# Reciprocal roots as a logarithm and an exponential on ScalarE, with stores split by rows, small inputs loaded in another order and a new order of the work

### Which function is being tuned?

```python
h = patches(x) @ W.T + b; h = concatenate([h, txt], axis=1)      # 32 x 816 x 64
h = h + attention(layernorm(h))        # one head of 64, softmax over 816 keys
h = h + moe(layernorm(h))              # router 64-32-6, top 2 of 6 experts, each 64-64-64-64
def layernorm(x): return (x - mean(x)) / sqrt(var(x) + 1e-5)
def moe(f):
    p = softmax(relu(f @ r1 + rb1) @ r2 + rb2); w = softmax(top2(p))
    return sum over the top 2 of w * (relu(relu(f @ w1 + b1) @ w2 + b2) @ w3 + b3)
```

### What does the change do?

The reciprocal roots of both norms move from GpSimd (one power) to ScalarE (a logarithm and an exponential with scale -0.5). The token bias and the text are loaded before the identity, and SyncE issues the load of the query weights once the text has landed. Image 0's diagonal is made in four pieces in place of three. Every store is issued as rows 0 to 95 and rows 96 to 101. The small copies of the last keys' rows (cut_last) move from VectorE to ScalarE. The order of instructions on all engines and the list of PSUM banks are new; image 0 has two waking products fewer.

```diff
-MAX_TILES = [(range(0, 4), range(4, 6), range(6, NT))] + [(range(0, 5), range(5, NT))] * (IMAGES - 1)
+MAX_TILES = [(range(0, 3), range(3, 4), range(4, 6), range(6, NT))] + [(range(0, 5), range(5, NT))] * (IMAGES - 1)
+STORED_ROWS = (slice(0, 96), slice(96, ROWS))
...
+            sp.wait_ge(text_loaded, 16)
             sp.dma_start(query_pack[:, :], query_in).then_inc(query_loaded, 16)
...
-                sp.dma_start(out[b][:, cols], h1[:, b, cols]).then_inc(stored, 16)
+                for rows in STORED_ROWS:
+                    sp.dma_start(out[b][rows, cols], h1[rows, b, cols]).then_inc(stored, 16)
...
             share_store(2)
+            share_load(2, 0)
             store(0, 0)
-            share_load(2, 0)
             share_load(2, 1)
             share_load(2, 2)
+            store(1, 0)
             store(3, 0)
-            store(1, 0)
             store(2, 0)
             store(3, 1)
...
         def _(pool):
...
-            root1(0, 0)
-            root1(0, 1)
             lift(0)
             subtract1(1, 0)
-            root1(1, 0)
+            add_bias(2, 0)
+            diagonal(0, 0)
+            diagonal(0, 1)
             norm1(1, 0)
...
         def _(pe):
...
             embed(0, 0)
             embed(0, 1)
             wake(0, 0)
-            prepare_turned(0)
             wake(0, 1)
             wake(0, 2)
             wake(0, 3)
             wake(0, 4)
+            prepare_turned(0)
             embed(1, 0)
-            wake(0, 5)
             norm1_turned(0, 0)
             prepare_score(0)
+            norm1_turned(0, 1)
+            prepare_first(0)
+            query(0)
...
-            back(2, 0)
             back(3, 1)
+            back(2, 0)
...
         def _(act):
             act.dma_start(embed_w[:, :], embed_in).then_inc(embed_loaded, 16)
-            act.dma_start(early[:, :], early_in).then_inc(early_loaded, 16)
+            bias_columns = columns(EARLY, "token_bias")
+            act.dma_start(token_bias[0:SEEN], early_in[0:SEEN, bias_columns]).then_inc(bias_loaded, 16)
             act.dma_start(h1[SEEN:ROWS, :, :], text_in).then_inc(text_loaded, 16)
+            act.dma_start(ident, early_in[:, columns(EARLY, "ident")]).then_inc(ident_loaded, 16)
...
+            def root(b, k, p=0):
+
+                act.wait_ge(var_ready[k][b], p + 1)
+                values, into = (tokens_of(x[k][:, b, :], b, k, p) for x in (var, rstd))
+                act.activation(into, values, ACT.Ln).then_inc(logs_made[k][b % 2], 1)
+                act.wait_ge(logs_made[k][b % 2], b // 2 * len(PARTS[b % 2] if k == 1 else WHOLE[b]) + p + 1)
+                act.activation(into, into, ACT.Exp, scale=-0.5).then_inc(rstd_ready[k][b], 1)
...
         def _(dve):
...
-            dve.wait_ge(early_loaded, 16)
+            dve.wait_ge(bias_loaded, 16)
...
+            subtract1(0, 1)
             variance1(0, 0)
-            subtract1(0, 1)
             variance1(0, 1)
             norm1(0, 0)
+            norm1(0, 1)
             add_bias(1, 0)
-            norm1(0, 1)
             total1(1, 0)
```

More of the change, by code:

```diff
@@ L96 @@
     (0, ("wake", 4), 7, 1),
-    (1, ("embed", 0), 0, 1),
+    (0, ("turned",), 0, 1),
+    (1, ("embed", 0), 1, 1),
+    (0, ("norm1", 0), 0, 1),
+    (0, ("score_w",), 2, 1),
+    (0, ("norm1", 1), 3, 1),
+    (0, ("first_w",), 4, 1),
+    (0, ("query",), 0, 2),
     (0, ("wake", 5), 7, 1),
-    (0, ("norm1", 0), 3, 1),
-    (0, ("score_w",), 4, 1),
     (0, ("wake", 6), 7, 1),
-    (0, ("norm1", 1), 0, 1),
-    (0, ("wake", 7), 7, 1),
-    (0, ("query",), 4, 2),
-    (3, ("embed", 0), 6, 1),
@@ L106 @@
[L106 to L119, removed]
+    (0, ("scores", 0), 2, 2),
+    (2, ("embed", 0), 5, 1),
+    (0, ("scores", 1), 2, 2),
@@ L120 @@
+    (0, ("scores", 2), 4, 2),
+    (3, ("embed", 0), 6, 1),
+    (0, ("scores", 3), 2, 2),
+    (0, ("scores", 4), 4, 2),
+    (0, ("wake", 7), 7, 1),
+    (0, ("scores", 5), 2, 2),
+    (0, ("shift", 0), 0, 1),
+    (0, ("scores", 6), 4, 2),
+    (1, ("norm1", 0), 0, 1),
     (0, ("scores_t", 0), 2, 2),
-    (0, ("shift", 1), 5, 1),
+    (0, ("scores_t", 1), 4, 2),
+    (1, ("query",), 2, 2),
+    (0, ("shift", 1), 1, 1),
+    (0, ("scores_t", 2), 4, 2),
     (1, ("scores", 0), 6, 2),
-    (0, ("scores_t", 1), 2, 2),
@@ L124 @@
[L124 to L135, removed]
+    (0, ("scores_t", 3), 0, 2),
+    (1, ("scores", 1), 4, 2),
+    (0, ("scores_t", 4), 6, 2),
+    (1, ("scores", 2), 0, 2),
@@ L136 @@
+    (0, ("scores_t", 5), 4, 2),
+    (1, ("scores", 3), 6, 2),
+    (0, ("blend",), 0, 1),
+    (1, ("scores", 4), 4, 2),
+    (1, ("scores", 5), 6, 2),
+    (2, ("norm1", 0), 1, 1),
     (1, ("scores", 6), 4, 2),
-    (0, ("scores_t", 6), 6, 1),
-    (1, ("shift", 0), 0, 1),
+    (2, ("query",), 6, 2),
+    (0, ("scores_t", 6), 1, 1),
+    (1, ("shift", 0), 2, 1),
     (2, ("scores", 0), 4, 2),
-    (1, ("shift", 1), 1, 1),
-    (2, ("scores", 1), 4, 2),
-    (2, ("scores", 2), 0, 2),
+    (2, ("scores", 1), 1, 2),
@@ L143 @@
+    (1, ("shift", 1), 3, 1),
+    (2, ("scores", 2), 4, 2),
+    (3, ("norm1", 0), 1, 1),
+    (2, ("scores", 3), 2, 2),
     (1, ("scores_t", 0), 4, 2),
-    (3, ("norm1", 0), 6, 1),
-    (1, ("scores_t", 1), 0, 2),
-    (2, ("scores", 3), 4, 2),
     (2, ("scores", 4), 0, 2),
[L148 to L151, removed]
-    (1, ("scores_t", 4), 6, 2),
-    (3, ("query",), 0, 2),
-    (2, ("shift", 0), 2, 1),
-    (1, ("scores_t", 5), 4, 2),
@@ L173 @@
[L173 to L176, removed]
+    (1, ("scores_t", 1), 2, 2),
+    (2, ("scores", 5), 4, 2),
+    (3, ("query",), 0, 2),
+    (2, ("scores", 6), 2, 2),
+    (0, ("attn",), 4, 2),
+    (1, ("scores_t", 2), 2, 2),
+    (2, ("shift", 0), 6, 1),
+    (3, ("scores", 0), 4, 2),
+    (2, ("shift", 1), 7, 1),
+    (1, ("scores_t", 3), 2, 2),
+    (2, ("scores_t", 0), 6, 2),
+    (3, ("scores", 1), 4, 2),
+    (2, ("scores_t", 1), 2, 2),
@@ new lines @@
+    (1, ("scores_t", 4), 6, 2),
+    (3, ("scores", 2), 4, 2),
+    (2, ("scores_t", 2), 2, 2),
+    (1, ("scores_t", 5), 6, 2),
+    (3, ("scores", 3), 4, 2),
+    (2, ("scores_t", 3), 2, 2),
+    (3, ("scores", 4), 6, 2),
+    (2, ("scores_t", 4), 4, 2),
+    (3, ("scores", 5), 2, 2),
+    (1, ("blend",), 7, 1),
+    (2, ("blend",), 6, 1),
+    (1, ("scores_t", 6), 5, 1),
+    (0, ("norm2",), 4, 1),
+    (3, ("scores", 6), 2, 2),
+    (0, ("router",), 4, 1),
+    (1, ("attn",), 2, 2),
+    (0, ("logits",), 7, 1),
@@ L177 @@
     (3, ("shift", 0), 0, 1),
-    (2, ("scores_t", 5), 2, 2),
+    (2, ("scores_t", 5), 4, 2),
+    (3, ("scores_t", 0), 2, 2),
     (3, ("shift", 1), 1, 1),
-    (3, ("scores_t", 0), 6, 2),
+    (3, ("scores_t", 1), 4, 2),
     (2, ("scores_t", 6), 0, 1),
[L182 to L187, removed]
-    (3, ("scores_t", 3), 0, 2),
-    (1, ("router",), 5, 1),
-    (0, ("hidden1", 0), 2, 2),
@@ L191 @@
-    (3, ("scores_t", 4), 6, 2),
-    (1, ("logits",), 4, 1),
-    (3, ("scores_t", 5), 0, 2),
+    (3, ("scores_t", 2), 2, 2),
+    (2, ("attn",), 4, 2),
+    (0, ("bias",), 7, 1),
+    (1, ("norm2",), 6, 1),
+    (3, ("scores_t", 3), 0, 2),
+    (3, ("scores_t", 4), 2, 2),
+    (0, ("weights",), 4, 1),
     (3, ("blend",), 5, 1),
-    (0, ("weights",), 4, 1),
+    (1, ("router",), 7, 1),
+    (1, ("logits",), 0, 1),
+    (3, ("scores_t", 5), 2, 2),
     (3, ("scores_t", 6), 4, 1),
     (2, ("norm2",), 6, 1),
-    (2, ("router",), 4, 1),
@@ L199 @@
-    (2, ("logits",), 7, 1),
-    (1, ("weights",), 0, 1),
-    (0, ("hidden2", 0), 2, 2),
[L202 to L207, removed]
+    (2, ("router",), 7, 1),
+    (2, ("logits",), 0, 1),
+    (1, ("weights",), 6, 1),
+    (0, ("expert_w",), 7, 1),
+    (3, ("attn",), 2, 2),
+    (0, ("hidden1", 0), 0, 2),
+    (1, ("hidden1", 0), 4, 2),
+    (0, ("hidden1", 1), 6, 2),
@@ L208 @@
+    (0, ("hidden2", 0), 2, 2),
+    (1, ("hidden1", 1), 0, 2),
+    (0, ("hidden1", 2), 6, 2),
     (0, ("hidden2", 1), 4, 2),
-    (2, ("hidden1", 1), 2, 2),
-    (0, ("hidden2", 2), 0, 2),
+    (2, ("hidden1", 0), 0, 2),
+    (0, ("moe",), 2, 2),
+    (0, ("hidden2", 2), 6, 2),
+    (1, ("hidden2", 0), 0, 2),
     (1, ("hidden1", 2), 4, 2),
[L212 to L234, removed]
@@ L235 @@
-    (2, ("hidden2", 2), 2, 2),
-    (3, ("hidden2", 1), 6, 2),
+    (2, ("hidden1", 1), 6, 2),
+    (3, ("norm2",), 4, 1),
+    (1, ("hidden2", 1), 6, 2),
+    (3, ("router",), 5, 1),
+    (2, ("weights",), 0, 1),
+    (0, ("back",), 2, 2),
+    (3, ("logits",), 1, 1),
+    (1, ("moe",), 4, 2),
+    (1, ("hidden2", 2), 6, 2),
+    (3, ("hidden1", 0), 0, 2),
+    (3, ("hidden1", 1), 2, 2),
+    (2, ("hidden1", 2), 6, 2),
+    (2, ("hidden2", 0), 0, 2),
+    (3, ("hidden1", 2), 2, 2),
+    (1, ("back",), 6, 2),
@@ L237 @@
+    (3, ("weights",), 5, 1),
+    (2, ("hidden2", 1), 2, 2),
+    (3, ("hidden2", 0), 0, 2),
+    (3, ("spread", 0), 4, 2),
+    (3, ("spread", 1), 6, 2),
+    (3, ("spread", 2), 2, 2),
+    (2, ("hidden2", 2), 4, 2),
+    (2, ("moe",), 6, 2),
+    (3, ("hidden2", 1), 2, 2),
```

(353 more changed lines are left out.)

78 lines of the change are left out of this document (24 added, 54 removed).

### What does the profiler show before the change?

The page is one execution under the profiler, slowest core; times in us unless marked ns, Lnnn a source line. Parts: engine busy times, 40 slices in busy tenths (PEclk is TensorE's granted clock), DMA queues, the critical chain, the costliest instruction groups (busy, mean ns, idle before and its releaser), DMA issues.

```text
span 134.3 us, 2389 instructions; the slowest of 8 cores (132.2 to 134.3 us)
## 1 busy us (share of the span) xinstructions
PE 121.0 (90%) x811; PEld 57.6 (43%) x811; DVE 87.6 (65%) x185; ACT 61.1 (45%) x117; POOL 42.9 (32%) x63
## 2 busy tenths in 40 slices
PE   6998898899899999999999989999997999999900
PEld 2664643443334454433553534445442544345500
DVE  0455598679966828871378498878739877839420
ACT  3122536971445687712357287443863246241100
POOL 6065369894490313009130764300040000000000
PEclk9999999999999999999999999999999999999975
DMA  4980220000231441000000000044894068100032
GB/s 110 161 279 26 52 66 0 5 0 0 54 72 22 108 103 38 0 0 0 5 0 0 0 0 0 6 129 104 185 260 114 8 169 232 40 0 5 8 102 79
DMA packets 10796, 8.53 MB, mean 64 GB/s; under 512 B 7788, under 2 KB 9081, under 8 KB 10780
## 3 DMA queue, kind: packets, MB, share of 16 engines
q1 hardware_dynamic: 10488, 8.14, 24.8%
q10 hardware_dynamic: 296, 0.23, 0.7%
HBM read 6.54 MB, written 1.73 MB: 62 GB/s over the span
## 4 chain that ended last, share of the span: by engine, by line
PE 61%; DVE 9%; issue 8%; DMA 7%; ACT 5%; SPq 3%; POOL 2%; DVEq 0%; POOLq 0%
PE work L915 13%; PE work L937 11%; DMA spread<-share_rows 5%; PE work L892 4%; DVE minus_max L1640 4%; PE work L1055 3%; PE work L1020 3%; ACT probs L1369 3%; PE work L1034 3%; PE work L955 2%; DMA patches<-in_patches 2%; SPq L611 2%; PE work L879 2%; PE work L811 2%; PE work L942 2%
## 5 line engine op out<-in xcount | busy, mean ns | idle before, releaser
L1640 DVE TENSOR_REDUCE minus_max<-work 128x1 f32<-128x816 f32 (+1 forms) x28 | 27.8, 1006 | 11.1 <-PE work L892 11.0
L671 POOL TENSOR_TENSOR rstd<-var,minus_half 102x8 f32<-102x8 f32 (+1 forms) x9 | 13.9, 1543 | 32.4 <-DVE var L1617 32.3
L1369 ACT ACTIVATE probs<-work 128x816 f32<-128x816 f32 x24 | 20.2, 852 | 7.2 <-PE work L915 6.8
L915 PE MATMUL work<-shifted,x 64*128 64x408 f32 x96 | 22.6, 545 | 0.9 <-ACT probs L1369 0.4
L937 PE MATMUL work<-probs,keys 128*64 128x408 f32 x96 | 20.1, 517 | 0.2 <-ACT probs L1369 0.2
L1769 DVE SCALAR_TENSOR_TENSOR scaled<-work,minus_b,spread 128x816 f32<-128x816 f32 x12 | 12.6, 1064 | 6.6 <-PE work L1055 2.8
L892 PE MATMUL work<-x_hi,query_hi 64*128 64x408 f32 x56 | 13.4, 467 | 0.6 <-ACT probs L1369 0.3
L1450 ACT ACTIVATE act<-work 128x816 f32<-128x816 f32 x12 | 9.9, 851 | 4.3 <-PE work L1020 4.3
L915 PEld LDWEIGHTS work<-shifted,x 64*128 64x128 f32 x96 | 8.0, 185 | 7.7 <-issue 6.3
L1020 PE MATMUL work<-x,expert_w 64*64 64x408 f32 x96 | 9.9, 510 | 0.3 <-DVE bias_sum L1570 0.3
L1034 PE MATMUL work<-act,late 64*64 64x408 f32 x48 | 10.1, 507 | 0.0
(11 more groups left out here) (136 smaller groups left out, 179.6 us busy)
## 6 DMA issues: line engine op xcount, KB each, us to landing
spread<-share_rows SPq DMA_DIRECT2D x18, 204.0 KB, 5.8
key_rows<-lifted_rows SPq DMA_DIRECT2D x8, 102.0 KB
keys<-key_rows SPq DMA_DIRECT2D x8, 96.0 KB
out<-h SPq DMA_DIRECT2D x3, 204.0 KB
late<-in_late SPq DMA_DIRECT2D x1, 409.5 KB, 7.8
patches<-in_patches SPq DMA_DIRECT2D x1, 392.0 KB, 7.2
last_keys<-key_rows SPq DMA_DIRECT2D x16, 6.0 KB
out<-h SPq DMA_DIRECT2D x2, 102.0 KB
```

The source lines that it names most:

```text
L671: pool.tensor_tensor(into, values, tokens_of(minus_half[:, :], b, k, p), ALU.pow).then_inc(rstd_ready[k][b], 1)
L915: mm = pe.matmul(bank(u, r)[:, 0:HALF], x1[rows, b % RING, k * P:(k + 1) * P], side(shifted[rows, b % 2, :], h), start=True, stop=True)
L1369: act.activation(probs[:, b % 2, 2 * k:2 * k + 2, h * HALF:(h + 1) * HALF], pair(u), ACT.Exp, scale=SCALE).then_inc(read[u.bank], 1)
L1640: dve.tensor_reduce(minus_max[0:n, b, t:t + 1], pair(u)[0:n], AX.XY, ALU.max, negate=True).then_inc(read[u.bank], 1)
```

### How fast was the old version?

| | |
|---|---|
| time, median of 3 runs | 137.27 us (137.14 to 137.76) |
| the profiled execution's own time | 136.11 us |
| its span, slowest core (all cores) | 134.3 us (132.2 to 134.3) |
| TensorE busy | 121.0 us, 90% |
| VectorE busy | 87.6 us, 65% |
| ScalarE busy | 61.1 us, 45% |
| GpSimd busy | 42.9 us, 32% |
| chain that ended last | TensorE 61%, VectorE 9%, issue 8%, DMA 7%, ScalarE 5%, GpSimd 2% |

### Did it help?

Slower: a run takes 13.2% more time than it did.

The changed kernel takes 154.71 us (median of 6 runs, 154.43 to 154.94), the kernel before 137.25 us. The ratio is 1.132, with a 95% interval of 1.124 to 1.140: slower by 13%. In some executions of any kernel here a core or a whole die had a lower granted clock and took some per cent longer; the ratios leave these out, the medians do not.

What follows compares the result with a forecast made beforehand. Bounds: a chain through all engines before 23 us, nearly full TensorE until 127 us, then mostly stores. 137.27 - 1.4 (front) - 0.3 (later roots) - 2.0 (tail) = 133.6 us, range 131.8 to 136.2 us.

Steps and rivals of the forecast that it cites:

- One load would serve: ScalarE's roots: one table set holds both logarithm and exponential, so one load is enough; no time charged for loads.
- the way in which every logarithm and exponential swaps the table: ScalarE's roots: eighteen loads of 1.28 us add 23 us, time about 144 us; chance of slower by over 0.5% 0.12.
- Front and shadow: Chain to image 0's and 1's first scores: about 1.4 us saved; later roots, hidden behind busy TensorE: 0.3 us saved.
- Tail: After 127 us, mostly stores: 96-row stores may spread over all 16 DMA engines, despite twice the issues; 2.0 us saved.

### Why was the prediction wrong?

The forecast was 133.6 us, faster, with a range of 131.8 to 136.2 us; the kernel takes 154.7 us. The main cause of the measured outcome is 18 loads of ScalarE's table. With them removed by one line that picks the set holding logarithm and exponential, the same kernel takes 130.7 us; so the loads cost 24.0 us and turn a gain of 6.5 us into a loss of 17.5 us. They cost twice: ScalarE holds up the others for longer, so that TensorE idles 11.5 us more, and TensorE works at a lower granted clock, so that it is busy for 12.4 us more with the same matmuls.

- **One load would serve: the step that failed.** The sum that gave 133.6 us held nothing for table loads. The forecast gave 0.12 to the way in which every logarithm and exponential swaps the table, and leaned on the Trainium skill, page "ScalarE: Activation LUTs", section "Table sets: the hidden batching unit". It says that a logarithm and then an exponential need one load, since one set has both. The trace shows 9 loads before the logarithms and 9 before the exponentials, 23.1 us of ScalarE, so as the kernel was built this does not hold; the measurement decides. With the set named by hand, the trace has a single load and the sentence is right. That a set exists which holds both functions does not mean that it is the one loaded. Which sets the 18 loads brought in, the trace does not say.
- **The price of that way, about 144 us, was too low.** It had the right number of loads, 18, and the right 1.28 us each. Of their 23 us it charged 10.4 us (144 less 133.6) and took the rest to be hidden by an engine half idle. The loads cost 24.0 us in the new order and 22.6 us in the old one. The charge for waiting was near what was seen: TensorE idled 11.5 us more. ScalarE works in order, so a root of 3.0 us holds up the norm that needs it and whatever stands behind it in the queue; one gap of 2.29 us ended with a copy that had stood behind a root. What the price left out is the clock. TensorE's busy time grew by 12.4 us for the same matmuls, and in the 20 us from 13 to 33 us its granted clock was 0.52. With six loads put into the first 30 us of the kernel with one table set, the time went from 130.7 to 141.6 us, 1.8 us per load; the later twelve cost 1.1 us each.
- **Front and shadow, 1.7 us saved (1.4 us on the chain of the first norms, 0.3 us from the later roots): too small, and only in part for the reason given.** With one table set the last addition ends at 125.8 us in place of 128.3 us, 2.5 us earlier. The forecast put most of it down to the root's 1.67 us on GpSimd against about 0.5 us on ScalarE. The price was right: with one set, a root takes 0.44 us (0.21 us a pass). But with the roots alone moved in the old order, and one set, the kernel took 138.2 us against 137.3 us: no gain. With all the rest of the change kept and the roots on GpSimd, the one run of five in which no core had a mean clock under 0.93 took 136.0 us, 1.3 us less than the kernel before. That kernel too has the shorter tail, worth 3.1 us, so the rest of it lost about 1.8 us (an estimate, from these two numbers). Both together bring 6.5 us. So the cheap root was seen to pay only with the new order. Which part of the new order makes the difference (the earlier loads, the four-piece diagonal, the copies moved to ScalarE) was not tried.
- **Tail, 2.0 us saved: measured 3.1 us** (6.0 to 2.9 us from the last addition to the end). Whole stores in the new order leave 4.5 us, so 1.6 us is the split and 1.5 us is the new order, in which the store of image 1 is issued ahead of image 3's (at 126.5 us SyncE still had four stores to issue before; in the new order with whole stores three were left at the end). This gain is there in the changed kernel as built too, whose tail is 2.9 us.

The slowest core's span in the changed kernel stands 2 to 7 us above that of the other cores (145.4 to 152.6 us). They differ in how long the half clock lasted; these are cores 0 and 7, from 24 to 32 us:

```profile
24.00:32.00 8.00, 6.53 (x34) 3.11 (x34) 5.09 (x7) 6.24 (x13) 7.05 (x12) 1.00 0.01 2
24.00:32.00 8.00, 7.63 (x26) 4.09 (x26) 5.38 (x7) 3.57 (x8) 5.51 (x9) 0.50 0.00 0
```

### What carries over to other kernels?

When a kernel gains a second ScalarE function that needs a table, count the table loads before anything else: if they alternate, name the set that holds both once, at the top. Loads on an in-order engine that feeds the chain cost here as much as they last, 24.0 us for 23.1 us, although that engine was half idle on average: part as idle time of TensorE, part through its clock, and most of all early in the kernel. A change of engine and a change of order may pay only together, so undo them one at a time before crediting either.

### What did the runs show of the hardware?

- A table load took 1.28 us in each of the 18 places, whatever ran around it, and the pass behind it began at once (a load from 8.36 to 9.64 us, the pass at 9.65 us). The two passes of a root took 0.21 us each, for 4 as for 8 elements per partition.
- TensorE's clock: after 1.87 us of work in 5 us, the granted clock was 0.52 over the next 20 us, although TensorE was busy for 17.2 of them. It also fell after a wait of 2.29 us that ended at 54.45 us: it was 0.93 from 53 to 55 us and 0.50 from 55 to 59 us, though TensorE was busy for all of these 4 us:

```profile
54.45 0.93 PE L888 MATMUL work<-x_hi,query_hi 64*128 64x408 f32 x3 [2.29 <-ACT shifted L1382]
```

```profile
53.00:55.00 2.00, 0.55 (x4) 0.58 (x5) 0.02 (x1) 1.21 (x5) 1.29 (x2) 0.93 0.38 84
55.00:59.00 4.00, 4.00 (x15) 1.82 (x15) 2.17 (x3) 1.53 (x3) 0.00 (x0) 0.50 0.24 54
```

- Even without the loads, with one table set, three of the eight cores had a granted clock of 0.79 from 16 to 24 us; they span 128.3 to 128.7 us, the others 126.8 to 128.7 us.
- With the stores cut into 96 and 6 of 102 rows, the end came 2.9 us after the last addition in place of 4.5 us, although SyncE issued twice as many.
